# First graph stage: high parts of the weights by casting transfers of GpSimd, low parts by VectorE

**Profile.** One profiled execution on the slowest core, in us unless ns is written; L12 is line 12 of the kernel. 1 busy time (PEld: TensorE's weight loads), 2 busy tenths in 40 slices (PEclk: granted clock), 3 DMA queues, 4 the chain that ended last, 5 costly groups with the idle time before them and its releaser, 6 DMA issues. The chain is left out here.

```text
span 1353.1 us, 17899 instructions
## 1 busy us (share of the span) xinstructions
PE 1045.4 (77%) x4859; PEld 857.6 (63%) x4859; DVE 935.8 (69%) x2520; ACT 835.2 (62%) x1562; POOL 497.7 (37%) x596
## 2 busy tenths in 40 slices
PE   1677458833989999962388788898988968939996
PEld 1565337722878788742367676677987858938775
DVE  7676668894666666632577773977888875637886
ACT  3665657675878888742244444977787755536663
POOL 1243550003766777614777730111222202212221
PEclk9898785555999999966688898999999985559998
DMA  4587002101888889974233210000000000034551
GB/s 197 175 275 264 31 8 63 55 1 56 247 258 241 271 252 296 227 142 116 81 82 111 51 30 0 1 1 1 1 1 1 1 1 3 1 95 139 165 165 61
DMA packets 67801, 140.94 MB, mean 104 GB/s; under 512 B 14256, under 2 KB 43456, under 8 KB 59904
## 3 DMA queue, kind: packets, MB, share of 16 engines
q0 software_dynamic: 21616, 82.86, 22.1%
q1 hardware_dynamic: 46096, 57.04, 12.6%
HBM read 100.29 MB, written 39.58 MB: 103 GB/s over the span
## 5 line engine op out<-in xcount | busy, mean ns | idle before, releaser
L916 POOL DMA_INDIRECT e_xt<-token_rows,slot_token x156 | 160.4, 1028 | 177.3 <-POOLq L90 130.1
L1000 DVE TENSOR_TENSOR e_hL<-e_hf,e_hH 128x512 fp32r<-128x512 f32 x156 | 108.2, 693 | 105.6 <-ACT e_hH L950 104.2
L1482 ACT ACTIVATE g_gates<-bank,lb 128x512 f32<-128x512 f32 (+1 forms) x252 | 141.6, 645 | 60.6 <-PE bank L262 57.0
L1458 POOL CAST g_xsL<-HL 128x512 fp32r<-128x512 f32 (+1 forms) x56 | 49.0, 877 | 243.7 <-PE bank L262 175.6
L1157 POOL DMA_INDIRECT f_y<-slot_rows,pos x128 | 123.6, 965 | 39.0 <-issue 39.0
L946 ACT ACTIVATE e_hf<-bank,e_bias 128x512 f32<-128x512 f32 x156 | 107.9, 691 | 21.1 <-PE bank L262 11.0
L260 PE MATMUL bank<-g_xsH,lwL 128*128 128x512 f32 (+1 forms) x204 | 75.4, 370 | 19.9 <-ACT g_xsH L1491 18.1
L950 ACT ACTIVATE e_hH<-bank,e_bias 128x512 fp32r<-128x512 f32 x117 | 80.3, 687 | 0.0
L260 PE MATMUL bank<-e_hH,e_w 128*128 128x512 f32 x156 | 63.6, 407 | 15.9 <-DVE e_hL L1000 15.8
L1876 ACT ACTIVATE i_hf<-bank,bias 128x512 f32<-128x512 f32 x64 | 44.5, 696 | 49.3 <-PE bank L262 47.4
L262 PE MATMUL bank<-g_xsH,lwH 128*128 128x512 f32 (+1 forms) x204 | 73.8, 362 | 0.0
(11 more groups left out here) (370 smaller groups left out, 3420.4 us busy)
## 6 DMA issues: line engine op xcount, KB each, us to landing
e_w<-split_parts POOLq DMA_DIRECT2D x39, 1024.0 KB, 6.1
split_parts<-b_parts SPq DMA_DIRECT2D x16, 1024.0 KB, 4.8
i_w<-last_parts POOLq DMA_DIRECT2D x32, 512.0 KB, 5.3
slot_rows<-e_yt SPq DMA_DIRECT2D x39, 256.0 KB, 4.6
b_raw<-in_tosplit SPq DMA_DIRECT2D x16, 512.0 KB, 5.7
XT<-in_x_tm SPq DMA_DIRECT2D x4, 1024.0 KB, 7.9
token_rows<-d_xt SPq DMA_DIRECT2D x16, 256.0 KB, 2.3
last_parts<-e_parts SPq DMA_DIRECT2D x8, 512.0 KB, 7.2
```

The source lines that it names most:

```text
L916: pool.indirect_dma_start(out=xt[:, j % XR, k, :], out_offset=None, in_=xs, in_offset=bass.IndirectOffsetOnAxis(ap=res.slot_token[:, c:c + ...
L1000: dve.tensor_tensor(hL[:, c % R, :], hf[:, c % 2, :], hH[:, c % R, :].bitcast(F32), ALU.subtract).then_inc(lod, 1)
L1458: pool.tensor_copy(w.shaped(xsL[:, v % XR, 0:w.n]), w.tokens(res.HL, g, c, s).bitcast(F32))\
L1482: ins = act.activation(gates[:, k % GR, gate, 0:w.n], ps[4 * u + gate][:, 0:w.n], ACT.Tanh if gate == 2 else ACT.Sigmoid, bias=res.lb[:, o ...
```

**Timings so far.**

| what | value |
|---|---|
| time, median of 3 | 1340.03 us |
| time of the profiled execution | 1354.67 us |
| its span in the trace | 1353.1 us |
| mean granted clock of TensorE | 0.846 |
| busy: PE / DVE / ACT / POOL | 1045.4 / 935.8 / 835.2 / 497.7 us |
| `split_parts<-b_parts` stores | 16 of 1024 KB, 4.8 us to landing |
| `b_raw<-in_tosplit` loads | 16 of 512 KB, 5.7 us to landing |
| VectorE cast of a piece (L371) | 16, mean 674 ns, 10.8 us in all |
| GpSimd subtraction of a piece (L311) | 16, mean 2514 ns, 40.2 us in all |

**Reference program.**

```python
def _L0_gnn_ref(features, A, W1, b1, g1, be1, W2, b2, g2, be2):
    A_norm = A + jnp.eye(n)
    deg = A_norm.sum(0) + A_norm.sum(1) - jnp.diagonal(A_norm)
    dinv = jax.lax.rsqrt(deg)
    A_hat = A_norm * dinv[:, None] * dinv[None, :]
    agg = jnp.einsum('nm,bmd->bnd', A_hat, features)      # 16 x 512 x 128
    h = jax.nn.relu(_batchnorm(agg.reshape(-1, d) @ W1.T + b1, g1, be1))
    ...
x = x + _L0_gnn_ref(_layernorm(x), adj, ...)      # stages p, b, c
x = x + _L0_ffn_ref(_layernorm(x), ...)           # experts: stage e, f
x = x + _L1_gnn_ref(_layernorm(x), adj, ...)      # graph and LSTMs: f, g
x = x + _L1_ffn_ref(_layernorm(x), ...)           # last block: i
```

**Patch.** A second set of 16 transfers, issued by GpSimd, reads each piece from HBM again and writes it as fp32r straight to the high half of `parts`, once the store from that buffer two batches earlier has landed. VectorE no longer casts; it waits for both loads and makes the low part itself. GpSimd's subtraction is gone.

```diff
+    def borrow(self, semaphore):
+        self.used.append(semaphore)
+        return semaphore
...
-        whi, wlo = sem("weights_high"), sem("weights_low")
+        wlo = sem("weights_low")
+        hin = [ctx.borrow(s) for s in res.software]
...
         @block.gpsimd
         def _(pool):
-            def weights_lo(t, u):
-                pool.wait_ge(whi, t + 1)
-                pool.tensor_tensor(parts[:, u, 1, :], raw[:, u, :], parts[:, u, 0, :].bitcast(F32),
-                                   ALU.subtract).then_inc(wlo, 1)
-
-            staggered(pool, B, [(weights_lo, 0)])
+            for t in range(B):
+                if t >= 2:
+                    pool.wait_ge(wout[t % 2], 16 * (t // 2 + 1))
+                pool.dma_start(parts[:, t % 2, 0, :], d["tosplit"][:, t * PIECE:(t + 1) * PIECE])\
+                    .then_inc(hin[t % 2], 16)
...
-            def weights_hi(t, u):
+            def weights_lo(t, u):
                 dve.wait_ge(win[u], t * 8 + (16 - 8 * u))
+                dve.wait_ge(hin[u], t * 8 + (16 - 8 * u))
                 dve.wait_ge(wout[u], t * 8 + (16 - 8 * u))
-                dve.tensor_copy(parts[:, u, 0, :], raw[:, u, :]).then_inc(whi, 1)
-
-            staggered(dve, B, [(x_lo, 0), (agg_lo, 1), (stats, 2), (weights_hi, 1)])
+                dve.tensor_tensor(parts[:, u, 1, :], raw[:, u, :], parts[:, u, 0, :].bitcast(F32),
+                                  ALU.subtract).then_inc(wlo, 1)
+
+            staggered(dve, B, [(x_lo, 0), (agg_lo, 1), (stats, 2), (weights_lo, 1)])
...
+        res.software = [ctx.enter_context(nc.semaphore(f"software{u}")) for u in range(2)]
```

**Predicted.** The prediction took the transfers as the bound: a pair grows from 10.95 to 14.1 us, +3.1 us times 8 = +25 us, with the freed 2.2 us hidden. It forecast 1365 us, range 1344 to 1396 us.

**Outcome.** The edit cost 1.4% of the run time.

The kernel after the change takes 1365.43 us, the median of 4 runs (1357.09 to 1368.31); 4 runs of the kernel before gave 1343.56 us beside it. The ratio is 1.0145 with a 95% interval of 1.0096 to 1.0194: slower by 13 to 26 us.

What follows compares the result with a forecast made beforehand.

Steps and rivals of the forecast that it cites:

- The bound was placed in the bytes: In the stage's pairs of batches, transfers become the bound: 4.19 MB take 14.1 us at share 0.86, against 10.95 before.
- a floor of 12.1 us a pair: Time to move a pair's 4.19 MB with engines never idle, at 347 GB/s; full overlap would give +9 us, about 1349.
- The chain: High half of a buffer: store landing 4.8 us, load landing 5.7, subtraction 1.36, together 11.9 us before any contention.
- Late weights: VectorE takes its work in order, so late weights make x_lo and with it TensorE late too; no size given.
- The 2.2 us a pair freed by taking GpSimd's subtraction away: Every second x_lo falls from 2.88 to 0.68 us, at most 17.6 us over eight pairs, but hidden under the transfers.
- VectorE's price: A 1024-column subtraction of 1.36 us replaces a 0.67 us cast: +1.4 us a pair, mostly beside TensorE's work.
- A casting transfer below the plain rate: The second weight load, if slower than a plain transfer, would lead to 1390 us and more.
- The forecast of +25 us: Stage growth from transfers as the bound: 14.1 - 10.95 = +3.1 us a pair, times eight pairs.

**Why the prediction was right in its number and not in its reason.**

The main cause of the slowdown is the round of a buffer. The high half of a buffer is loaded only after the store of two batches before has landed: store 5.13 us, load 6.93 us from issue to use, subtraction and issue of the next store 1.25 us, 13.31 us in all, for a pair of batches that took 10.95 us before. Two kernels that differ in this wait alone show it. With two buffers for the high half, the stage took 95.8 us from the start of VectorE's first operation on a piece of weights to that of its last, and the kernel 1358.78 us; with four, so that the load may run two batches further ahead, 77.7 us and 1340.74 us. The kernel before took 87.0 us for the same steps, and 1347.20 us beside these two.

- **The bound was placed in the bytes: this step failed.** The prediction took 24.12 MB at 69.5% of 100 us for a rate of 347 GB/s of full engines, and from it a floor of 12.1 us a pair; then it took the busy share of 0.86 of the kernel before for the most that would be used, which gave 14.1 us. Neither holds. A second read of the same size, added to the kernel before with nobody waiting for it, raised the share from 0.80 to 0.98 and the rate from 274 to 365 GB/s, and cost nothing: 87.0 us for those steps with and without it. With four high buffers the engines moved the bytes of the change at 383 GB/s and a share of 1.02, with the pair at 10.5 to 11.2 us. At 383 GB/s the 4.19 MB of a pair take 10.9 us, no more than the pair took before. The bytes do count in the round, through the time that a transfer takes to land: with the raw pieces loaded for the first two batches only, the pair took 11.0 to 12.5 us instead of 13.3. On the rate, the Trainium skill's page "DMA: Bandwidth & Descriptors", section "Bandwidth", puts the fabric's ceiling at 435 GB/s and says of transfers between HBM and SBUF that the HBM side, about 358 GB/s, binds; it gives about 358 for both cores of the HBM domain streaming, and 425 GB/s for a large load of one core alone. This launch runs on one core, and both rates measured here, 365 and 383 GB/s with loads and stores mixed, lie over the 358 and under the 425.
- **The chain was named, and given second place.** The prediction had store, load and subtraction at 11.9 us before contention; the measured round is 13.3 us. Its parts were named rightly, and the one mis-sized most is the load: 5.7 us was taken from the raw load, and the casting load that sets the round took 6.9 us to land. The 11.9 us should have been compared with the pair of 10.95 us at once: longer even uncontended, the round was the bound by itself.
- **Late weights would hold up x_lo, VectorE's subtraction in front of TensorE's matmuls, and so TensorE: right.** VectorE waited 21.4 us for the weights in 8 waits, and TensorE's waits for x_lo went from 17.2 to 22.7 us.
- **The 2.2 us a pair freed by taking GpSimd's subtraction away would be hidden: right.** No x_lo takes 2.88 us any more, and the stage still grew by 10.7 us. With VectorE making both parts and no second read, the freeing shows: the stage ends 13.6 us earlier than before. On the cause of the 2.88 us, the Trainium skill's page "SBUF — State Buffer", section "Who interferes with whom", says that a VectorE instruction with two SBUF inputs contends with a GpSimd instruction that reads SBUF; the trace agrees, with 2.88 us beside GpSimd's subtraction and 0.68 us in every x_lo without it.
- **VectorE's price was a little high.** The subtraction over 1024 columns takes 1.22 us, not the 1.36 us worked out from two of 0.68.
- **A casting transfer below the plain rate: it isn't.** Written as plain fp32, the second load left the stage within 1 us (98.6 against 99.6).
- **The forecast of +25 us met the measured +21.9 us by luck.** The sum multiplied a pair's growth, 14.1 - 10.95 us, by eight, and both ends of it make the growth too large. A pair costs 13.3 us, not 14.1. And 10.95 us was the pair at its best: before, those steps took 87.0 us, 11.6 us a pair, since some pairs took 12.6 us. In one of these the part from 68.75 us took 7.2 us at a granted clock of TensorE of 0.79, where the same part of a quick pair took 5.6 us at 1.00. The steps grew by 12.6 us; the tail behind the last one shrank, from 3.12 us (cast and GpSimd's subtraction up to the issue of the store) to 1.25; so in the traces the stage grew by 10.7 us, less than half of the 25.
- **What stays open.** The medians differ by 21.9 us (13 to 26), the two traces by 13.6. The profiled execution of before took 1354.67 us, 11 us over its median. Other kernels show the same gap against before: with the second load as plain fp32 the medians differ by 21.0 us and the ends of the stage by 10.2, and with VectorE making both parts the medians give 3.4 us and the traces 13.6. Between the kernels with two and four high buffers there is no gap, 18.0 us in the medians and 18.1 us in the steps. An execution of before at its median must be shorter somewhere than the one profiled; there is one trace of it, and no run here says where. So the traces account for 10.7 of the 21.9 us, and the rest has no shown place.

**What to carry to other kernels.**

Before an extra transfer is costed by its bytes, write down the round of its buffer: the store's landing, then the load's landing, then the work on it, and compare it with the time that the buffer's turn lasts now. If the round is longer, the loop takes that time however idle the transfer engines are, and more buffers for that one half mend it (18 us here, with four instead of two). A busy share of the transfer engines near 0.9 is no proof that they are full: a read that nobody waits for, added to the kernel before, tells whether there is room.

**What the runs showed of the hardware.**

The busy share of the transfer engines follows the bytes only roughly, and dividing by it does not give their best rate. At shares of 0.80, 0.98 and 1.02 (the kernel before, the same with a second read, four high buffers) the core moved 274, 365 and 383 GB/s, which is 342, 372 and 375 GB/s for a share of 1; at 0.88 and 0.94 two kernels held up by their buffers moved 309 and 317, which is 351 and 337.

The same transfer takes longer to land when the engines are busier with others. In the kernel after, the 512 KB casting load took 6.9 us from 113.18 us, where the core moved 384 GB/s at a share of 1.02, and 4.6 us from 104.35 us, with 216 GB/s at 0.68 until 108.90. With four high buffers the 512 KB raw load took 8.2 us at 1.02, against 5.7 us at 0.80 before. The mean share of a kernel is no full measure of it: the store of 1 MB landed in 4.1 us at 0.77 and in 5.2 us at 0.88, but in 4.9 us at 0.98 with the second read.

After a wait of several us TensorE ran at its lower clock first. In the kernel after, it had been idle 4.74 us at 95.36 us, and its next matmuls follow each other at 0.43 us until 98.51, then at 0.23. The granted clock was 0.50 from 95.36 to 98.50 us and 0.95 from 98.50 to 101.50: the lower and the higher of its two clocks, 1.2 and 2.4 GHz. After the wait of 3.25 us that ended at 108.68 us the same is seen, with 0.54 from 108.70 to 112.40 us and 0.99 behind it.

```profile
95.36 0.80 PE L264 MATMUL bank<-ahH,b_xL 128*128 128x512 f32 x1 [4.74 <-DVE b_xL L358]
95.95 0.63 PE L265 MATMUL bank<-ahL,b_xH 128*128 128x512 f32 x1
96.38 0.63 PE L266 MATMUL bank<-ahH,b_xH 128*128 128x512 f32 x1
...
98.51 0.53 PE L265 MATMUL bank<-ahL,b_xH 128*128 128x512 f32 x1
98.88 0.39 PE L266 MATMUL bank<-ahH,b_xH 128*128 128x512 f32 x1
99.11 0.40 PE L264 MATMUL bank<-ahH,b_xL 128*128 128x512 f32 x1
```

The granted clock from 66 to 126 us fell from 0.94 to 0.86 with the change and was 1.00 with four buffers, so the late weights cost TensorE twice, in waiting and in pace. The second part set no time of its own here: the store, the load and the subtraction that add up to the pair of 13.31 us hold no matmul.
